# TensorE's order with P's quarters and G pieces in pairs, residual and choice moved, and gathers gated by VectorE in parts of 24, 24 and 16

## The chip, the cores and the metric

One core of one Trainium2 chip. The metric is the device time of one execution in microseconds (us); less is better. The kernel is a program with one hand-written instruction stream for each engine: TensorE (PE), VectorE (DVE), ScalarE (ACT), GpSimd (POOL) and SyncE (SP). The streams meet by semaphores alone.

## The reference

x has 64 sequences of 128 rows of 128 numbers; each sequence has a context of 77 rows of 96 numbers.

```python
def _L0_xattn_ref(query, context, w_q, w_kv, w_out, b_out):
    q = query @ w_q                                  # 16 heads of 64
    k, v = jnp.split(context @ w_kv, 2, axis=-1)
    ...
    scores = jnp.einsum('bhqd,bhkd->bhqk', q, k) * SCALE
    attn = jax.nn.softmax(scores, axis=-1)
    out = jnp.einsum('bhqk,bhkd->bhqd', attn, v)
    ...
    return out @ w_out + b_out

def _L0_ffn_ref(x, router_w, w1, w2, w3, sw1, sw2, sw3):
    logits = x2 @ router_w.T                         # 8 experts
    _, idx = jax.lax.top_k(jax.nn.softmax(logits, axis=-1), 2)
    rw = jnp.take_along_axis(logits, idx, axis=-1)   # the gates
    ...
    for e in range(E):
        h = jax.nn.silu(x2 @ w1[e].T) * (x2 @ w3[e].T)
        moe_out = moe_out + gate[:, e:e + 1] * (h @ w2[e].T)
    sh = jax.nn.silu(x2 @ sw1.T) * (x2 @ sw3.T)
    return moe_out + sh @ sw2.T                      # reshaped

x = x + xattn(layernorm(x), ctx)
x = x + ffn(layernorm(x))
```

## The kernel before

**Attention.** One sequence is worked on per slot. `slot(t)` stands in each engine's stream, for t from -4 to 64. In slot t TensorE makes the scores of sequence t (`scores`, line 1265, three blocks of 6, 6 and 4 heads, each in a bank of its own), its values (`values`), the product of P and V for sequence t - 1 (`pv`, lines 1321 to 1323), the output projection of sequence t - 2 (`project`, lines 1208 to 1210), and the transposes of later rows and the logits (`turn`). The scores need no separate q and k: G is a weight folded beforehand, times the context of a group of GB = 4 sequences. It is made for the next group while this one is used, four pieces per slot (`g_piece(0)` to `g_piece(3)`, three matmuls each, lines 1195 to 1197), copied by ScalarE (`g_out`, line 720).

P is the softmax's numerator. VectorE takes the maxima (`piece_max`, line 1029) and subtracts them (`piece_sub`, line 1039); ScalarE takes the exponentials. TensorE turns P in four quarters of four heads, `p_turn(c)` (line 1331), into two banks in turn. ScalarE copies a quarter rounded (`pt_high`, line 730), VectorE its remainder (`pt_low`, line 1070); `p_turn(c)` waits for `pt_low(c - 2)`. GpSimd makes the remainder of the heads' output (`O_low`, line 558), xb, x2 and xln. VectorE's `residual(t)` (line 907) adds the projection to the input; it waits for the projection of slot t and for `turn_out(t)`, ScalarE's copy of the bank behind it.

The order within a slot is written by hand. For TensorE: scores, values, G piece 0, pv, P quarter 0, G piece 1, quarter 1, G piece 2, project, turn, quarters 2 and 3, G piece 3. For VectorE: maxima 0 and 1, subtraction 0, residual of the slot before, maximum 2, subtractions 1 and 2, V's remainder, sums and products of the heads' output, choice and tables where the slot has them, pt_low(0) and (1), the moments, pt_low(2) and (3).

**Routing.** The choice of two experts for 8 sequences is cut into four pieces, `choose(c, k)` (CHOOSE_AT says in which slots; `best_of`, lines 939 to 941, opens two of them). GpSimd computes the places (`place`, slots of PLACE_AT) and scatters each row to its experts' places in DRAM (`scatter`, line 508, one indirect DMA per sequence and choice). VectorE makes the tables of a part in 12 pieces (`tables`, TAB_AT). SP clears the edges of each expert's stretch (line 384) and loads the rows.

**FFN.** It runs over NR = 44 routed steps of 512 rows (two pieces of 256, each with its expert) and then 16 shared steps. TensorE turns the rows (line 1378), multiplies into the hidden columns and out (lines 1439 and 1440, two steps behind, LAG = 2); VectorE makes the two hidden products (lines 1128 and 1135); ScalarE copies a routed result to ysb (line 809), SP stores it. The sequences are cut into three parts (PART, 16, 24 and 24 sequences); a part's steps (ROUTED, 12, 16 and 16) must all be stored before its results may be gathered. The parts have DRAM areas of their own.

**Gathers.** Round u (of 32) is quad u // 2 and choice u % 2: four indirect DMAs of GpSimd, one per sequence (`gather`, line 624), into a ring of YR = 8 buffers (called ctx_raw in the profile). Before a part's first round GpSimd waits for the stores of the part; before each round it waits for add u - 8. For the first GATED = 24 rounds GpSimd multiplies the rows by their gates (`gate_row`, line 634, two rounds behind the gather) and VectorE adds the round at once (line 1154). For the last 8 rounds VectorE multiplies and adds in one, sequence by sequence (line 1160). A planner (`add_at`, with SET_PACE and SET_AGE) picks the FFN loop in which VectorE's add of round u stands. `shared_add` (line 1145) adds the shared expert's result. GpSimd reaches its gathers after its last slots, with the scatters.

```python
PART = [16, 24, 24]
```

Of the kernel before, what the change touches and what calls it, by code (L numbers as in the profile page):

```python
# [9 lines left out]
GB = 4  # L10
# [18 lines left out]
CB = 8  # L29
NCH = NB // CB  # L30
PART = [16, 24, 24]
# [34 lines left out]
def program(nc, x_d, ctx_d, wq_d, wk_d, wv_d, wo_d, bo_d, rw_d, w1_d, w3_d, w2_d,  # L66
# [6 lines left out]
    with stack:  # L73
# [76 lines left out]
        with ExitStack() as phase_a:  # L150
            def early(name, shape, dt=F):
# [55 lines left out]
                 "d_pick p_base p_gate p_cg "  # L207
# [105 lines left out]
        SET_PACE, SET_AGE = 1.65, 5  # L313
        GATED = 24
# [143 lines left out]
        def _(pool):  # L458
# [168 lines left out]
            def gate_row(u, i):  # L627
                b, k = u // 2 * GB + i, u % 2
                if i == 0:
                    gathered(pool, u)  # L630
                    pool.wait_ge(s["d_gate"], b // CB + 1)
                col = k * CB + b % CB
                rows = Yr[:, u % YR, i * D:(i + 1) * D]
                pool.tensor_tensor(rows, rows, best[:, b // CB, col:col + 1].broadcast_to([128, D]),  # L634
                                   ALU.mult).then_inc(s["p_gate"], 1)

# [3 lines left out]
            GATE_AGE = 2  # L640
            for u in range(2 * NS + GATE_AGE):
                if u < 2 * NS:
                    p = batch_part(u // 2 * GB)
                    if u // 2 * GB == sum(PART[:p]) and u % 2 == 0:
                        for r in range(3):
                            pool.wait_ge(s[f"st_y{r}"], 16 * len(range(r, first_of(p + 1), 3)))
                        pool.wait_ge(s["d_posy"], p + 1)
                    wait(pool, "e_add", u - YR + 1)
                    if 0 < u < GATE_AGE:
                        gathered(pool, u - 1)  # L650
                for i in range(GB):
                    if u < 2 * NS:
                        gather(u, i)
                    if 0 <= u - GATE_AGE < GATED:
                        gate_row(u - GATE_AGE, i)

        @block.scalar
        def _(act):
# [35 lines left out]
            def slot(t):  # L694
# [52 lines left out]
                if now:  # L747
                    pt_high(0)
                if gon:
                    g_out(1)  # L750
                if now:
                    pt_high(1)
                if gon:
                    g_out(2)
# [4 lines left out]
                if now:  # L759
                    pt_high(2)  # L760
                if on(t - 4, 0, NB):
                    x2_high(t)
                if now:
                    pt_high(3)
                if on(t + 1, FIRST, NB - GB) and j == GB - 1:
                    context_high(t + 1)
                if gon:
                    g_out(3)
                if t == 0:
# [51 lines left out]
        def _(dve):  # L821
# [201 lines left out]
            def slot(t):  # L1023
# [51 lines left out]
                if on(t, 0, NB):  # L1075
                    piece_max(0); piece_max(1); piece_sub(0)
                if on(t, 3, LAST):
                    residual(t - 1)
                if on(t, 0, NB):
                    piece_max(2); piece_sub(1); piece_sub(2)  # L1080
                if on(t, 0, NB):
                    v_low(0); v_low(1)
                if on(t, 1, NB + 1):
                    sums(0); sums(1); normed(0); sums(2); normed(1); normed(2)
                for c, k in CHOOSE_AT.get(t, []):
                    choose(c, k)
                for p in range(NP):
                    if t in TAB_AT[p]:
                        tables(p, TAB_AT[p].index(t))
                if on(t, 0, NB):  # L1090
                    pt_low(0); pt_low(1)
# [11 lines left out]
                if on(t, 2, S_AMAX + 1):  # L1103
                    ffn_largest(t - 1)
                if t == S_AMAX + 1:
# [3 lines left out]
                if on(t, 0, NB):  # L1109
                    pt_low(2); pt_low(3)  # L1110
# [36 lines left out]
            def add_gathered(u):  # L1147
# [4 lines left out]
                if u < GATED:  # L1152
                    wait(dve, "p_gate", GB * (u + 1))
                    last = dve.tensor_tensor(X4(q), X4(q), Yr[:, u % YR, :], ALU.add)
                else:
                    gathered(dve, u)
# [358 lines left out]
```

## Time and profile before

| | |
|---|---|
| runs, us | 995.14, 997.15, 998.63; median 997.15 |
| profiled execution, us | 997.0; its span 995.1, granted clock of TensorE 0.976 |
| busy in the span, us | PE 934.2 (94%), DVE 820.4 (82%), ACT 637.7 (64%), POOL 743.6 (75%) |
| attention slots | start of the scores of slot 1 at 35.98, of slot 60 at 651.93 |
| FFN | TensorE's last matmul ends at 961.3 |

The span runs from the first to the last instruction of the profiled execution; the 1.9 us around it belong to the time but not to the profile. Times in rows are us from the span's start. "Busy" counts instructions of an engine; a DMA-issuing instruction of GpSimd is one, of SP it is told as SPq. Behind a row, a bracket gives the idle time of the engine just before it and what ended it.

### The profile page before, as it was taken

What the parts mean: (1) busy time and instruction counts of PE and PEld (TensorE: products, weight loads), DVE (VectorE), ACT (ScalarE), POOL (GpSimd) and SP (SyncE); (2) the same over time, 40 slices, a digit from 0 to 9 for tenths busy, and PEclk for the clock granted to TensorE, in tenths of its full rate; (3) what the DMA queues carried; (4) which work ended last, traced back from release to release, by engine and by line L of the source; (5) the groups of instructions that cost most, each with busy time, mean ns of one, the idle gap of its engine ahead of it and who ended that gap; (6) DMA issues with size and microseconds to landing.
All of it is one profiled execution on the core that took longest, in us unless ns stands there. A gap on an engine that the chain in (4) does not pass through costs nothing. (4 is left out here: it accounts for less than half of the span.)

```text
span 995.1 us, 29059 instructions
## 1 busy us (share of the span) xinstructions
PE 934.2 (94%) x9838; PEld 783.0 (79%) x9838; DVE 820.4 (82%) x1912; ACT 637.7 (64%) x1354; POOL 743.6 (75%) x1107
## 2 busy tenths in 40 slices
PE   7999999999999999999999999987799999999960
PEld 6688887887888878888888788875698999997750
DVE  4899989989999999999999999999466566565762
ACT  4677878987777777877777787765344444444310
POOL 4446556778788888878987888886854685888885
PEclk9999999999999999999999999999799999999985
DMA  9224344334343344432334333335456576668542
GB/s 263 66 48 84 78 101 109 96 75 89 93 96 81 60 87 63 71 76 62 77 87 91 80 66 73 76 79 129 106 147 189 164 190 172 171 168 168 128 148 76
DMA packets 224893, 106.55 MB, mean 107 GB/s; under 512 B 160704, under 2 KB 215520, under 8 KB 224000
## 3 DMA queue, kind: packets, MB, share of 16 engines
q1 hardware_dynamic: 216560, 87.91, 37.9%
q0 software_dynamic: 8192, 16.79, 6.6%
q8 instruction: 84, 1.38, 0.6%
q14 instruction: 57, 0.47, 0.2%
HBM read 38.59 MB, written 34.60 MB: 74 GB/s over the span
## 5 line engine op out<-in xcount | busy, mean ns | idle before, releaser
L558 POOL TENSOR_TENSOR O_lo<-O,O_hi 128x512 f16<-128x512 f32 x128 | 146.6, 1166 | 112.4 <-ACT O_hi L738 111.8
L1070 DVE TENSOR_TENSOR pt_lo<-Q,pt_hi 77x512 f16<-77x512 f32 x256 | 169.2, 683 | 26.4 <-ACT pt_hi L730 24.8
L730 ACT ACTIVATE pt_hi<-Q 77x512 f16<-77x512 f32 x256 | 150.4, 590 | 27.7 <-PE Q L1331 21.9
L508 POOL DMA_INDIRECT xs<-x2cat,pos x128 | 131.7, 1029 | 45.6 <-issue 43.0
L706 ACT ACTIVATE v_hi<-W,sc 77x512 f16<-77x512 f32 x128 | 87.7, 687 | 116.6 <-PE W L1197 116.1
L1331 PE MATMUL Q<-ident,P 128*77 128x128 f32 x1024 | 152.2, 278 | 8.8 <-DVE pt_lo L1070 7.7
L624 POOL DMA_INDIRECT ctx_raw<-ys,pos_y x128 | 127.2, 994 | 36.0 <-issue 24.5
L1265 PE MATMUL S<-G,xTm 128*128 128x462 f32 (+1 forms) x384 | 144.6, 512 | 0.4 <-ACT G L720 0.4
L1331 PEld LDWEIGHTS Q<-ident,P 128*77 128x77 f32 x1024 | 115.8, 147 | 14.8 <-issue 10.6
L1265 PEld LDWEIGHTS S<-G,xTm 128*128 128x128 f32 x384 | 69.8, 190 | 52.1 <-issue 43.0
L1029 DVE TENSOR_REDUCE top<-S 128x6 f32<-128x462 f32 (+1 forms) x192 | 107.1, 574 | 1.6 <-PE S L1265 1.4
L1321 PE MATMUL S<-v_hi,pt_hi 96*128 96x65 f16 x1024 | 103.5, 196 | 2.5 <-issue 1.5
L720 ACT ACTIVATE G<-W 128x308 f32<-128x308 f32 x252 | 104.9, 417 | 1.4 <-PE W L1197 1.4
L1039 DVE TENSOR_TENSOR P<-S,top 128x462 f32<-128x462 f32 (+1 forms) x192 | 104.9, 573 | 0.0
L1322 PE MATMUL S<-v_lo,pt_hi 96*128 96x65 f16 x1024 | 102.9, 193 | 0.0
L1321 PEld LDWEIGHTS S<-v_hi,pt_hi 96*128 96x128 f16 x1024 | 94.5, 97 | 10.2 <-DVE P L1039 2.8
L1323 PE MATMUL S<-v_hi,pt_lo 96*128 96x65 f16 x1024 | 102.5, 193 | 0.0
L1195 PE MATMUL W<-cg_hi,a_hi 96*128 96x308 f32 x252 | 96.7, 384 | 1.6 <-DVE X L907 1.6
L713 ACT ACTIVATE P<-P 128x462 f32<-128x462 f32 (+1 forms) x192 | 96.1, 534 | 0.8 <-DVE P L1039 0.7
L1323 PEld LDWEIGHTS S<-v_hi,pt_lo 96*128 96x128 f16 x1024 | 95.8, 97 | 0.0
L1322 PEld LDWEIGHTS S<-v_lo,pt_hi 96*128 96x128 f16 x1024 | 95.7, 99 | 0.0
L1208 PE MATMUL W<-wo_hi,OT_hi 128*128 128x128 f16 x512 | 90.8, 222 | 0.9 <-DMA OT_lo<-O_lo 0.9
(270 smaller groups left out, 2863.8 us busy)
## 6 DMA issues: line engine op xcount, KB each, us to landing
ys<-ysb SPq DMA_DIRECT2D x44, 256.0 KB
xg_early<-xs SPq DMA_DIRECT2D x60, 128.0 KB
xp<-x2cat SPq DMA_DIRECT2D x64, 64.0 KB, 1.6
y_out<-X SPq DMA_DIRECT2D x16, 256.0 KB
xg_late<-xs SPq DMA_DIRECT2D x28, 128.0 KB, 2.4
xs<-zero_in SPq DMA_DIRECT2D x24, 128.0 KB, 2.6
X<-x_in SPq DMA_DIRECT2D x9, 256.0 KB, 2.7
xs<-x2cat,pos POOLq DMA_INDIRECT x128, 3.1
```

The lines of the kernel that those rows point to most:

```text
L508: pool.indirect_dma_start(out=xs_d[batch_part(b)][:, :], out_offset=index(pos, b, k), in_=x2cat[:, b % RING, :], in_offset=None).then_inc( ...
L558: pool.tensor_tensor(O_lo[:, half_], O[:, (t + 1) % 2, half_], O_hi[:, half_], ALU.subtract).then_inc(s["p_Olo"], 1)
L624: pool.indirect_dma_start(out=Yr[:, u % YR, i * D:(i + 1) * D], out_offset=None, in_=ys_d[batch_part(b)][:, :], in_offset=index(pos_y, b, ...
L720: act.activation(G[:, half_ * GB:half_ * GB + GB, 4 * j + k, :], g_bank(t, k).rearrange("p (b n) -> p b n", b=GB), ACT.Copy).then_inc(s["a ...
L730: act.activation(pt_hi[0:NK, j % 2, c * 512:(c + 1) * 512], QB[q_bank(j, c)][0:NK, :], ACT.Copy).then_inc(s["a_PThi"], 1)
L1029: dve.tensor_reduce(top[:, j % 2, lo:hi], SB[p][:, 0:(hi - lo) * NK].rearrange("p (h k) -> p h k", k=NK), AX.X, ALU.max).then_inc(s["d_max ...
L1070: dve.tensor_tensor(pt_lo[0:NK, j % 2, c * 512:(c + 1) * 512], QB[q_bank(j, c)][0:NK, :], pt_hi[0:NK, j % 2, c * 512:(c + 1) * 512], ALU.s ...
L1265: pe.matmul(SB[p][:, 0:(hi - lo) * NK], xTm[:, j % 2, 0:NQ], G_flat[:, ds((half_ * GB + j) * HK + lo * NK, (hi - lo) * NK)], start=True, s ...
L1321: pe.matmul(out, ph, v_hi[:, b, h, :], start=True, stop=False)
L1322: pe.matmul(out, ph, v_lo[:, b, h, :], start=False, stop=False)
L1323: last = pe.matmul(out, pl, v_hi[:, b, h, :], start=False, stop=True)
L1331: last = pe.transpose(QB[q_bank(j, c)][0:NK, i * NQ:(i + 1) * NQ], P[:, j % 2, h * NK:(h + 1) * NK], ident[:, :])
```

## The change

- TensorE's slot: scores, values, G piece 0, pv, quarters 0 and 1, G pieces 1 and 2, project, G piece 3, turn, quarters 2 and 3.
- ScalarE's order goes with it: pt_high(0) and (1), g_out(1) and (2), O_high, turn_out, pt_high(2) and (3), the context's copy, g_out(3), x2_high.
- VectorE: `residual(t)` stands in its own slot t, just before pt_low(2), and no longer in the next slot between the subtractions; pt_low(2) and (3) come before `powers(2)` and `ffn_scales`; choice and tables come before the sums.
- New waits: the turns of the weights' maxima wait for residuals, and G's piece 0 waits for the maxima and the scales in two slots.
- PART is 24, 24 and 16, so ROUTED becomes 16, 16 and 12. The tables' slots go from 27 to 50, 51 to 70 and 73 to 84 to 35 to 58, 59 to 74 and 75 to 86.
- GpSimd multiplies no gathered rows; all 32 rounds are multiplied and added by VectorE in the way of the last 8. With SET_PACE 1.3 the planner puts the adds into the FFN loops 26, 27, 28, 30, 31, 32, 34, 35, 36, 38, 39, 40, 42, 43, 44, 46, 47, 48, 50, 51, 52, 53, 55, 56, 57, 59, 60, 61, 63, 64, 65 and 66.

```diff
--- before.py
+++ after.py
@@ -28,7 +28,7 @@
 NCH = NB // CB
-PART = [16, 24, 24]
+PART = [24, 24, 16]
 NP = len(PART)
@@ -310,8 +310,7 @@
 
-        SET_PACE, SET_AGE = 1.65, 5
-        GATED = 24
+        SET_PACE, SET_AGE = 1.3, 5
         add_at, free = [], 0.0
@@ -624,35 +623,18 @@
 
-            def gate_row(u, i):
-                b, k = u // 2 * GB + i, u % 2
-                if i == 0:
-                    gathered(pool, u)
-                    pool.wait_ge(s["d_gate"], b // CB + 1)
-                col = k * CB + b % CB
-                rows = Yr[:, u % YR, i * D:(i + 1) * D]
-                pool.tensor_tensor(rows, rows, best[:, b // CB, col:col + 1].broadcast_to([128, D]),
-                                   ALU.mult).then_inc(s["p_gate"], 1)
-
             for t in range(LAST + 1, TAIL + 1):
...
             pool.wait_ge(s["w2_done"], 1)
-            GATE_AGE = 2
-            for u in range(2 * NS + GATE_AGE):
-                if u < 2 * NS:
-                    p = batch_part(u // 2 * GB)
-                    if u // 2 * GB == sum(PART[:p]) and u % 2 == 0:
-                        for r in range(3):
-                            pool.wait_ge(s[f"st_y{r}"], 16 * len(range(r, first_of(p + 1), 3)))
-                        pool.wait_ge(s["d_posy"], p + 1)
-                    wait(pool, "e_add", u - YR + 1)
-                    if 0 < u < GATE_AGE:
-                        gathered(pool, u - 1)
+            for u in range(2 * NS):
+                p = batch_part(u // 2 * GB)
+                if u // 2 * GB == sum(PART[:p]) and u % 2 == 0:
+                    for r in range(3):
+                        pool.wait_ge(s[f"st_y{r}"], 16 * len(range(r, first_of(p + 1), 3)))
+                    pool.wait_ge(s["d_posy"], p + 1)
+                wait(pool, "e_add", u - YR + 1)
                 for i in range(GB):
-                    if u < 2 * NS:
-                        gather(u, i)
-                    if 0 <= u - GATE_AGE < GATED:
-                        gate_row(u - GATE_AGE, i)
+                    gather(u, i)
 
@@ -745,27 +727,21 @@
                 if now:
-                    pt_high(0)
+                    pt_high(0); pt_high(1)
                 if gon:
-                    g_out(1)
-                if now:
-                    pt_high(1)
-                if gon:
-                    g_out(2)
+                    g_out(1); g_out(2)
                 if old:
...
                 if now:
-                    pt_high(2)
-                if on(t - 4, 0, NB):
-                    x2_high(t)
-                if now:
-                    pt_high(3)
+                    pt_high(2); pt_high(3)
                 if on(t + 1, FIRST, NB - GB) and j == GB - 1:
...
                     g_out(3)
+                if on(t - 4, 0, NB):
+                    x2_high(t)
                 if t == 0:
@@ -1073,20 +1049,16 @@
                 if on(t, 0, NB):
-                    piece_max(0); piece_max(1); piece_sub(0)
-                if on(t, 3, LAST):
-                    residual(t - 1)
-                if on(t, 0, NB):
-                    piece_max(2); piece_sub(1); piece_sub(2)
+                    piece_max(0); piece_max(1); piece_sub(0); piece_max(2); piece_sub(1); piece_sub(2)
                 if on(t, 0, NB):
                     v_low(0); v_low(1)
-                if on(t, 1, NB + 1):
-                    sums(0); sums(1); normed(0); sums(2); normed(1); normed(2)
                 for c, k in CHOOSE_AT.get(t, []):
...
                         tables(p, TAB_AT[p].index(t))
+                if on(t, 1, NB + 1):
+                    sums(0); sums(1); normed(0); sums(2); normed(1); normed(2)
                 if on(t, 0, NB):
@@ -1102,12 +1074,14 @@
                     ffn_largest(t - 1)
+                if on(t, 2, LAST - 1):
+                    residual(t)
+                if on(t, 0, NB):
+                    pt_low(2); pt_low(3)
                 if t == S_AMAX + 1:
...
                     ffn_scales()
-                if on(t, 0, NB):
-                    pt_low(2); pt_low(3)
 
@@ -1149,16 +1123,12 @@
                 wait(dve, "e_add", u)
-                if u < GATED:
-                    wait(dve, "p_gate", GB * (u + 1))
-                    last = dve.tensor_tensor(X4(q), X4(q), Yr[:, u % YR, :], ALU.add)
-                else:
-                    gathered(dve, u)
-                    dve.wait_ge(s["d_gate"], q * GB // CB + 1)
-                    for i in range(GB):
-                        b, col = q * GB + i, u % 2 * CB + (q * GB + i) % CB
-                        last = dve.scalar_tensor_tensor(X[:, b, :], Yr[:, u % YR, i * D:(i + 1) * D], best[:, b // CB, col:col + 1],
-                                                        X[:, b, :], ALU.mult, ALU.add)
+                gathered(dve, u)
+                dve.wait_ge(s["d_gate"], q * GB // CB + 1)
+                for i in range(GB):
+                    b, col = q * GB + i, u % 2 * CB + (q * GB + i) % CB
+                    last = dve.scalar_tensor_tensor(X[:, b, :], Yr[:, u % YR, i * D:(i + 1) * D], best[:, b // CB, col:col + 1],
+                                                    X[:, b, :], ALU.mult, ALU.add)
                 last.then_inc(s["e_add"], 1)
@@ -1246,11 +1216,13 @@
                 wait(pe, "a_xT", turn_count(-1 if n == 1 else S_AMAX + 1))
+                wait(pe, "d_res", 0 if n == 1 else S_AMAX)
                 pe.transpose(WB[2][0:3, T_AMAX:T_AMAX + 128], of[:, 0:3], ident[:, :]).then_inc(s["m_turn"], 1)
...
                 wait(pe, "a_xT", turn_count(-1 if n == 1 else S_AMAX + 2))
+                wait(pe, "d_res", 0 if n == 1 else S_AMAX + 1)
                 pe.matmul(WB[2][:, T_POW:T_POW + 3], wide3[0:3, :], ident[0:3, 0:3], start=True, stop=True).then_inc(s["m_pow"], 1)
@@ -1287,6 +1259,10 @@
                             pe.wait_ge(s["scale_step"], 1)
+                        if t == S_AMAX + 2:
+                            pe.wait_ge(s["m_wide"], 2)
+                        if t == S_AMAX + 3:
+                            pe.wait_ge(s["f_step"], 1)
                         if t < 0:
@@ -1340,24 +1316,19 @@
                 if now:
-                    p_turn(0)
+                    p_turn(0); p_turn(1)
                 if gon:
-                    g_piece(1)
-                if now:
-                    p_turn(1)
-                if gon:
-                    g_piece(2)
+                    g_piece(1); g_piece(2)
                 if on(t, 2, LAST):
                     project(t)
+                if gon:
+                    g_piece(3)
                 if any(turns(t)):
...
                     amax_turn(1, am3, "amax_all")
-                if gon:
-                    g_piece(3)
-                if t == -1:
                     amax_spread(1)
```

## Rows read from the trace of the kernel before

**Rows 1.** The chain that ended last, shares of the span by line.
```profile
POOL ctx_raw L624 10%; POOL ctx_raw L634 3%; POOL xs L508 1%; PE W L1439 1%; PE W L1440 1%; PE Q L1378 1%; PE Q L1439 1%; PE S L1196 1%; PE S L1195 1%; PE Q L1440 1%; PE S L1197 1%; PE W L1197 1%; PE W L1195 1%; PE W L1196 1%; POOL O_lo L558 1%
```

**Rows 2.** Stretches: us, busy of PE, PEld, DVE, ACT, POOL, clock, DMA share, GB/s.
```profile
875.00:900.00 25.00, 25.00 (x237) 22.95 (x235) 14.48 (x21) 12.35 (x20) 22.36 (x31) 1.00 0.75 169
975.00:1000.00 25.00, 0.00 (x0) 0.00 (x0) 4.55 (x16) 0.00 (x0) 11.30 (x12) 0.56 0.20 55
```

**Rows 3.** Timeline of TensorE, attention: start us, us, line, operation, out<-in, count.
```profile
401.10 2.23 PE L1265 MATMUL S<-G,xTm 128*128 128x462 f32 x6
...
410.86 0.39 PE L1195 MATMUL W<-cg_hi,a_hi 96*128 96x308 f32 x1
411.08 0.30 PE L1196 MATMUL W<-cg_lo,a_hi 96*128 96x308 f32 x1
...
411.37 2.23 PE L1265 MATMUL S<-G,xTm 128*128 128x462 f32 x6
...
421.79 2.23 PE L1265 MATMUL S<-G,xTm 128*128 128x462 f32 x6
```

**Rows 4.** Timeline of VectorE, attention.
```profile
403.96 0.34 DVE L907 SCALAR_TENSOR_TENSOR X<-W,so,xb 128x128 f32<-128x128 f32 x1
...
411.33 1.37 DVE L1070 TENSOR_TENSOR pt_lo<-Q,pt_hi 77x512 f16<-77x512 f32 x2 [0.44 <-ACT pt_hi L730]
...
419.21 0.22 DVE L941 TENSOR_TENSOR eqs<-eqs,kc 128x64 f32<-128x64 f32 x1
...
669.64 1.16 DVE L941 TENSOR_TENSOR eqs<-eqs,kc 128x64 f32<-128x64 f32 x1
```

**Rows 5.** Timeline of GpSimd, gathers.
```profile
783.71 0.99 POOL L624 DMA_INDIRECT ctx_raw<-ys,pos_y  x1 [0.30 <-issue]
...
787.52 0.95 POOL L624 DMA_INDIRECT ctx_raw<-ys,pos_y  x1 [0.30 <-issue]
...
843.33 0.98 POOL L624 DMA_INDIRECT ctx_raw<-ys,pos_y  x1 [9.05 <-DMA ys<-ysb]
...
844.90 0.98 POOL L624 DMA_INDIRECT ctx_raw<-ys,pos_y  x1 [0.16 <-issue]
...
874.88 1.46 POOL L624 DMA_INDIRECT ctx_raw<-ys,pos_y  x1 [0.16 <-issue]
...
986.19 0.94 POOL L624 DMA_INDIRECT ctx_raw<-ys,pos_y  x1 [0.30 <-issue]
...
988.71 0.94 POOL L624 DMA_INDIRECT ctx_raw<-ys,pos_y  x1 [0.30 <-issue]
```

**Rows 6.** Timeline of ScalarE, the copies of the results of steps 26 and 27.
```profile
835.96 0.60 ACT L809 ACTIVATE ysb<-W 128x512 f32<-128x512 f32 x1 [1.75 <-PE W L1440]
...
840.16 0.60 ACT L809 ACTIVATE ysb<-Q 128x512 f32<-128x512 f32 x1 [1.75 <-PE Q L1440]
```

**Rows 7.** Timeline of VectorE, FFN and end.
```profile
874.80 0.68 DVE L1154 TENSOR_TENSOR X<-X,ctx_raw 128x512 f32<-128x512 f32 x1
...
961.69 0.75 DVE L1145 SCALAR_TENSOR_TENSOR X<-Q,fs,X 128x512 f32<-128x512 f32 x1 [0.44 <-PE Q L1440]
...
986.44 1.14 DVE L1160 SCALAR_TENSOR_TENSOR X<-ctx_raw,best,X 128x128 f32<-128x128 f32 x4 [4.00 <-DMA ctx_raw<-ys,pos_y]
...
991.44 1.14 DVE L1160 SCALAR_TENSOR_TENSOR X<-ctx_raw,best,X 128x128 f32<-128x128 f32 x4 [3.85 <-DMA ctx_raw<-ys,pos_y]
```

**Rows 8.** Timeline of SP's queue, two clears of edges.
```profile
750.23 1.29 SPq L384 DMA_DIRECT2D xs<-zero_in  x2
```

**Rows 9.** Timeline of ScalarE, attention.
```profile
401.56 0.45 ACT L664 ACTIVATE cg_hi<-ctx_raw 96x308 fp32r<-96x308 f32 x1
401.91 0.42 ACT L720 ACTIVATE G<-W 128x308 f32<-128x308 f32 x1
...
410.70 0.59 ACT L730 ACTIVATE pt_hi<-Q 77x512 f16<-77x512 f32 x1
```

**Rows 10.** Timeline of GpSimd, attention's end.
```profile
669.56 2.27 POOL L558 TENSOR_TENSOR O_lo<-O,O_hi 128x512 f16<-128x512 f32 x2 [0.75 <-ACT O_hi L738]
```

More of the change, by code:

```diff
@@ L206, in program @@
                  "p_ve p_rstd p_xb p_xln p_x2f p_x2lo p_lg p_M p_pos p_step p_Olo "
-                 "d_pick p_base p_gate p_cg "
+                 "d_pick p_base p_cg "
                  "f_T e_T f_C f_A f_B f_y e_hC e_hA e_X e_add g_sC g_sA g_y "
```

## The prediction

> **What bounds the kernel now.** I read the chain of waits first, then the busy time by stretch, then the timeline of one engine at a time where the change touches it. In the chain the gathers of line 624 on GpSimd have by far the largest share of any line, 10% of the span, and the products between them, line 634, the next [rows 1]. In the last 25 us TensorE does nothing while GpSimd still works; in the stretch from 875 on TensorE is full and VectorE has 10 us to spare in 25 [rows 2]. So there are two bounds, one behind the other: TensorE until its last matmul, then GpSimd's queue of gathers. In the attention, slots of TensorE follow each other without a hole: a plain slot takes 411.37 - 401.10 = 10.27, one with a piece of the choice 421.79 - 411.37 = 10.42 [rows 3]. VectorE is close behind: in the plain slot it idles only 0.44 before pt_low(2) [rows 4].
>
> All times below are set against the profiled execution: span 995.1, 997.0 with what lies around it; the median of the runs, 997.15, is the same.
>
> **Gathers: the large term.** While GpSimd multiplies between gathers, one gather follows another after 1.57 (843.33 to 844.90); without products after 1.26 (986.19 to 988.71 is two) [rows 5]. Before, part 1 was released at 843.33, after 9.05 of waiting for the store of its last step; all 96 gathers of the parts 1 and 2 then ran in one queue to 988.71 [rows 5]. The result of step 27, the last of part 1, was copied at 840.16, and steps lie 840.16 - 835.96 = 4.20 apart [rows 6]; from copy to release is 3.17.
>
> Now the parts end with the steps 15, 31 and 43. Part 0 is released at 840.16 - 12 x 4.20 + 3.17 = 792.9; GpSimd is through with its scatters by then (the first gather of before began at 783.71 [rows 5]). 48 gathers of 1.26 end at 853.4. Part 1 is released 4 steps later than before, at 843.33 + 16.8 = 860.1, so GpSimd stands idle for 6.7; 48 more end at 920.6. Part 2's last result is there by 840.16 + 16 x 4.20 + 3.17 = 910.5, so nothing is waited for, and 32 gathers end at 960.9. The last lands 2.73 after its issue (988.71 to the product at 991.44 [rows 5, 7]): 963.6. The ring of eight holds nothing up: round 20 would start at 900.4 and needs add 12, which the planner puts into loop 42, at 840.16 + 12 x 4.20 = 890.6.
>
> VectorE takes the 96 products that GpSimd loses. A round's four cost 1.14 where one add of 0.68 stood [rows 7]. It has room in every loop [rows 2], the planned adds come some 20 us behind the landings, and what is queued behind an add, the two hidden products, has more than a loop until TensorE asks for its buffer. I cost this at nothing; uncovered, 24 rounds would cost 24 x (1.14 - 0.68) = 11 [rows 7]. The last shared add ends at 961.69 + 0.75 = 962.4 [rows 7]; the rounds 28 to 31 come behind it, 4 x 1.14 = 4.6, which gives 967.0. From the last product's end, 992.58, to the end of the span is 2.5 today [rows 7]. The end comes to 969.5, **a gain of 25.6**. At the end VectorE's adds are late next, not GpSimd.
>
> The tables of parts 1 and 2 and the clearing of edges move with the parts. Two clears hold SP's queue for 1.29 [rows 8] in a loop of 4.20, in as many loops as before, and the rows that wait for them are loaded three loops ahead. Taken as nothing; between -1.3 and +1.3 for each of four loops.
>
> **TensorE's order: 0.** The same matmuls run. A G piece behind quarters opens with a matmul that holds the engine 0.22 (410.86 to 411.08); the other two share 0.29 until the scores begin at 411.37 [rows 3]. Pairing saves one such opening, 0.22 - 0.14 = 0.08. G's piece 3 now opens behind the projection, for which there is no row: between no extra and 0.22 more. Over 60 slots that is -5 to +13. The nearest row is the opening behind the quarters, saved once and paid once: 0.
>
> **P's last quarters directly before the next scores.** The length of piece 3 goes from between them, 411.37 - 410.86 = 0.51 [rows 3]. So pt_high(2), pt_low(2) and the next maxima come 0.51 later against TensorE. Against this the residual, 0.34 at 403.96 [rows 4], leaves the way between the maxima and the subtractions, and fills the idle 0.44. I find the last subtraction about 0.2 before the product with V that needs its bank: no stall, **0**, with the whole 0.51 as the bad end. New waits lie in the slots 10 to 12: the turn of the weights' maxima waits for a residual, and G's piece 0 for the maxima and the scales, with the rest of TensorE's slot queued behind it. VectorE gives the same instructions in another order there; taken as 0, at worst 0.51 in each of three slots, 1.5. ScalarE's x2_high goes behind G's copy; GpSimd's x2_low waits for it, and the scatters need that slots later: 0.
>
> **G's copy in every fourth slot: +3.** The first slot of a group needs all of G, so its third block of scores waits for g_out(3) of the slot before, which stands behind the context's copy (401.56, then 401.91 to 402.33, that is 1.23 after the scores began [rows 3, 9]). Now pt_high(2) starts 0.67 - 0.51 = 0.16 before the scores [rows 3, 9]; two quarters of about 0.5, the context's 0.35 and G's 0.42 end at 1.6. The third block starts at about three quarters of the scores' 2.1, at 1.55, and must load its weights first. 15 slots at 0.2 are 3; at best 0, at worst the whole shift of 0.36, 5.4.
>
> **The choice before the sums: -2.** The three instructions of a piece, the last at 419.21 [rows 4], stand before pt_low(1), on which p_turn(3) waits; this is the 0.15 by which that slot is longer. p_turn(3) now comes 0.51 later, so the wait should go. 24 such slots hold 3.6; I take half. At best -3.6. At worst each piece now meets GpSimd's reading: at 669.64 the choice's line 941 took 1.16, beside O_low on GpSimd, which began at 669.56 [rows 4, 10]; at 419.21 the same line took 0.22 [rows 4]. The meeting cost 0.94, and 24 of them would be +23.
>
> **Slots 61 to 63: -3.** There G is over, VectorE is the bound, and each has such a meeting, 0.94. With the choice ahead of the sums, O_low comes after it: 3 x 0.94 = 2.8. At worst 0.
>
> **Sum**: 0 + 0 + 3 - 2 - 3 - 25.6 = -27.6; 997.0 - 27.6 = 969.
>
> **Rivals.**
> *The pitch stays at 1.57*, because it is set by the transfers under TensorE's load and not by products. Then the 80 gathers after 860.1 end at 985.7, and 2.7 + 1.1 + 2.5 give a span of 992.0; with the small terms' -2 and the 1.9 around the span it is 992. For it: the 1.26 was read after TensorE's end, when nothing else moves. Against it: under TensorE's load the first four gathers, from 783.71 to 787.52, stand 1.27 apart [rows 5], before any product.
>
> *Products in the gathers' way, slower.* Place: from 825 on, every gather has about one VectorE product beside it, both of whose inputs lie in SBUF. The gather at 874.88 took 1.46 instead of 0.98 [rows 5], 0.48 more, beside an add of VectorE at 874.80 [rows 7]. 80 gathers of the last stretch would then end 38.4 later, at 999.3, and the span 2.7 + 1.1 + 2.5 behind that, at 1005.6; with the -2 and the 1.9 it is 1005. It decides from (995.1 - 965.2) / 80 = 0.37 a gather on, where the gain is eaten up. Against it: beside the products at 986.44 [rows 7] the gather at 986.19 took 0.94 [rows 5], and few gathers of before are stretched. The Trainium skill, page SBUF — State Buffer, section Who interferes with whom, says that a VectorE instruction with two SBUF inputs and a GpSimd instruction that reads SBUF exclude each other, whichever issued first holding the ports to its end. By that rule every product could hold up a gather, and the time would be this rival's 1005. The tail's 0.94 speaks against it at this pace.
>
> *The choice meets GpSimd in 24 slots*: 23 instead of -2, 994. For it: GpSimd makes x2, xb and xln where the choice now stands. Against: its hits of before are with O_low.
>
> *The late quarters stall the product with V*: 60 x 0.51 = 31, so 1000. Against: VectorE's idle 0.44 and the residual's 0.34 make up for them.
>
> **How the numbers follow.** The forecast, with its small terms anywhere within their bounds, has 0.80; the pitch 0.04, the products in the way 0.04, the choice 0.07, the late quarters 0.05. 969 is the likeliest. The range takes the order's bounds in part and half of the choice's: from 957 to 986, which leaves out most of the rivals, and holds 0.8. A measurement of this kernel can tell 0.3%, 3 us, from no change. Faster by more: the forecast, the pitch, and the choice, 0.91. Within: half of the late quarters, rounded up, 0.03. Slower: the products and the rest, 0.06.
>
> **What would show it.** Right: gathers 1.25 to 1.30 apart throughout, from about 791 to 959; TensorE's last matmul near 960, the end of the span 8 after it; plain slots of 10.2 to 10.35; choice slots no longer than 10.4; the first slot of each group 0.2 longer. Wrong: gathers of over 1.2 beside products, idle time of TensorE before line 1321, a choice instruction of over 0.5, or VectorE waiting for a gather before TensorE has ended.

## The result and the profile after

The changed kernel takes 967.52 us (median of 8 runs, 965.24 to 968.84), the kernel before in the same comparison 997.56: a ratio of 0.9695 [0.9681, 0.9709], 30.0 us less. The forecast was 969.0. The profiled execution has a span of 965.2; it took 966.96. I read it in the order of the prediction: the bound, the gathers, the end, the attention.

From the busy times of the page (first part), after:

```profile
PE 931.7 (97%) x9838; PEld 789.3 (82%) x9838; DVE 826.8 (86%) x1984; ACT 637.5 (66%) x1354; POOL 699.5 (72%) x1011
```

TensorE has nearly the same busy time as before in a span 30 shorter. GpSimd has 96 instructions less, the products. In the busy time by stretch (columns as in [rows 2]) GpSimd is no longer full, VectorE has taken the work, and the last 25 us hold TensorE's end:

```profile
875.00:900.00 25.00, 25.00 (x224) 22.15 (x222) 16.77 (x36) 12.48 (x20) 19.08 (x20) 1.00 0.90 178
940.00:965.00 25.00, 17.12 (x126) 13.84 (x124) 19.69 (x48) 4.66 (x8) 12.70 (x14) 0.95 0.46 154
```

The gathers, first in the view by line (ns: shortest, median, longest, and the first and last start), then in the timeline of GpSimd (answers to [rows 5]):

```profile
L623 POOL DMA_INDIRECT ctx_raw<-ys,pos_y x128: 941/947/1072, 788.6 to 955.7; - x128
```

```profile
788.59 0.98 POOL L623 DMA_INDIRECT ctx_raw<-ys,pos_y  x1 [9.01 <-DMA ys<-ysb]
...
847.61 0.94 POOL L623 DMA_INDIRECT ctx_raw<-ys,pos_y  x1 [0.30 <-issue]
856.28 0.94 POOL L623 DMA_INDIRECT ctx_raw<-ys,pos_y  x1 [7.73 <-DMA ys<-ysb]
...
955.72 0.95 POOL L623 DMA_INDIRECT ctx_raw<-ys,pos_y  x1 [0.31 <-issue]
```

Each part is released by the store of its last step, GpSimd idles 7.73 before part 1 (forecast 6.7), and the 80 gathers behind it start (955.72 - 856.28) / 79 = 1.26 apart. Not one of the 128 takes over 1.07, though VectorE makes its 128 products in the same stretch. Eight take 1.03 to 1.07, and each of them began while a product was running; one is this, with the products beside it in VectorE's timeline:

```profile
954.35 1.06 POOL L623 DMA_INDIRECT ctx_raw<-ys,pos_y  x1 [0.30 <-issue]
```

```profile
954.25 1.13 DVE L1130 SCALAR_TENSOR_TENSOR X<-ctx_raw,best,X 128x128 f32<-128x128 f32 x4
```

At the end, in VectorE's timeline (answers to [rows 7]), four rounds of products stand behind the last shared add, as forecast:

```profile
957.16 0.75 DVE L1119 SCALAR_TENSOR_TENSOR X<-Q,fs,X 128x512 f32<-128x512 f32 x1
957.83 4.82 DVE L1130 SCALAR_TENSOR_TENSOR X<-ctx_raw,best,X 128x128 f32<-128x128 f32 x16
```

In TensorE's timeline of the attention (answers to [rows 3]) a plain slot is 10.26, a group's first slot 10.36:

```profile
305.81 2.24 PE L1237 MATMUL S<-G,xTm 128*128 128x462 f32 x6
316.07 2.34 PE L1237 MATMUL S<-G,xTm 128*128 128x462 f32 x6
326.43 2.24 PE L1237 MATMUL S<-G,xTm 128*128 128x462 f32 x6
```

Five slots with a piece of the choice got longer (22, 29, 37, 45 and 54, to between 10.78 and 11.04); most others came down to between 10.25 and 10.36. In VectorE's and GpSimd's timelines of the first of them, from 253.34 to 264.27, 10.93, line 935 takes 0.74, where the shortest of it is 0.23:

```profile
260.04 0.74 DVE L935 SCALAR_TENSOR_TENSOR rest<-pk,lgc 128x64 f32<-128x64 f32 x1
```

```profile
259.48 0.79 POOL L529 TENSOR_SCALAR x2f<-X,mv,rstd 128x128 f32<-128x128 f32 x1
260.25 0.45 POOL L584 TENSOR_TENSOR xb<-X,bo 128x128 f32<-128x128 f32 x1
```

The attention, taken from the scores of slot 1 to those of slot 63, went from 647.95 to 644.83; the copy of step 0's result, 724.25 before, is at 719.62.

### The profile page after: what moved, and what is told of

Same layout as the page of the kernel before. It is cut to its first block and busy times, and to the rows that moved or that the text cites. A ratio compares the mean times of both kernels' runs of the same rounds, so it can differ in the third digit from the quotient of the medians.

```text
span 965.2 us, 29010 instructions
## 1 busy us (share of the span) xinstructions
PE 931.7 (97%) x9838; PEld 789.3 (82%) x9838; DVE 826.8 (86%) x1984; ACT 637.5 (66%) x1354; POOL 699.5 (72%) x1011
## 5 line engine op out<-in xcount | busy, mean ns | idle before, releaser
L1046 DVE TENSOR_TENSOR pt_lo<-Q,pt_hi 77x512 f16<-77x512 f32 x256 | 163.8, 680 | 11.8 <-ACT pt_hi L712 10.5
L623 POOL DMA_INDIRECT ctx_raw<-ys,pos_y x128 | 121.9, 953 | 55.2 <-issue 37.8
L712 ACT ACTIVATE pt_hi<-Q 77x512 f16<-77x512 f32 x256 | 139.2, 589 | 16.0 <-PE Q L1307 5.6
L1307 PE MATMUL Q<-ident,P 128*77 128x128 f32 x1024 | 139.9, 278 | 7.7 <-DVE pt_lo L1046 6.8
L1307 PEld LDWEIGHTS Q<-ident,P 128*77 128x77 f32 x1024 | 111.7, 148 | 11.1 <-issue 9.7
L1237 PEld LDWEIGHTS S<-G,xTm 128*128 128x128 f32 x384 | 67.0, 191 | 53.4 <-issue 36.8
L1005 DVE TENSOR_REDUCE top<-S 128x6 f32<-128x462 f32 (+1 forms) x192 | 104.8, 572 | 0.5 <-PE S L1237 0.4
L1297 PEld LDWEIGHTS S<-v_hi,pt_hi 96*128 96x128 f16 x1024 | 94.5, 97 | 10.3 <-DVE P L1015 3.1
L702 ACT ACTIVATE G<-W 128x308 f32<-128x308 f32 x252 | 99.5, 422 | 1.4 <-PE W L1167 1.4
L1179 PE MATMUL W<-wo_lo,OT_hi 128*128 128x128 f16 x512 | 90.2, 220 | 0.0
```

Of the source, the lines that this page charges most:

```text
L623: pool.indirect_dma_start(out=Yr[:, u % YR, i * D:(i + 1) * D], out_offset=None, in_=ys_d[batch_part(b)][:, :], in_offset=index(pos_y, b, ...
L712: act.activation(pt_hi[0:NK, j % 2, c * 512:(c + 1) * 512], QB[q_bank(j, c)][0:NK, :], ACT.Copy).then_inc(s["a_PThi"], 1)
L1005: dve.tensor_reduce(top[:, j % 2, lo:hi], SB[p][:, 0:(hi - lo) * NK].rearrange("p (h k) -> p h k", k=NK), AX.X, ALU.max).then_inc(s["d_max ...
L1046: dve.tensor_tensor(pt_lo[0:NK, j % 2, c * 512:(c + 1) * 512], QB[q_bank(j, c)][0:NK, :], pt_hi[0:NK, j % 2, c * 512:(c + 1) * 512], ALU.s ...
L1237: pe.matmul(SB[p][:, 0:(hi - lo) * NK], xTm[:, j % 2, 0:NQ], G_flat[:, ds((half_ * GB + j) * HK + lo * NK, (hi - lo) * NK)], start=True, s ...
L1297: pe.matmul(out, ph, v_hi[:, b, h, :], start=True, stop=False)
```

## The experiments

Ratios are to the kernel before, with their 95% intervals; "attention" is the time from the scores of slot 1 to those of slot 63 in the trace of a run. A difference of less than 0.003 between two ratios is not told apart.

**The two halves of the change.** `attn_only` is the changed kernel with everything of the gathers as before, `gathers_only` the kernel before with everything of the gathers as changed.

```diff
 attn_only
-PART = [24, 24, 16]
+PART = [16, 24, 24]
-        SET_PACE, SET_AGE = 1.3, 5
+        SET_PACE, SET_AGE = 1.65, 5
+        GATED = 24
...
+                    if 0 <= u - GATE_AGE < GATED:
+                        gate_row(u - GATE_AGE, i)
```

Expected of `attn_only`: 

> The changed attention with the parts, gathers, products and planner of before. My theory (the attention brings the first routed result 4.6 us earlier, 719.62 against 724.25, and the queue of gathers only moves with it): 997.5 - 4.6 = 993, ratio 0.995 to 0.996, gathers still 1.57 apart beside products. As the prediction put it (the attention's terms sum to -2): 995.5. Rival, the attention's order is what brings the gain: 975 or less.

Expected of `gathers_only`: 

> The attention of before with the parts of 24, 24 and 16, no products on GpSimd and the new planner. My theory (the two halves add up): 967.5 + 4.6 = 972, TensorE's last matmul at 961, gathers 1.25 apart. By the prediction's term alone 997 - 25.6 = 971.5. Rival, attention and gathers help each other: 980 or more.

Measured: `attn_only` 993.69, 0.9964 [0.9951, 0.9977]; `gathers_only` 971.30, 0.9741 [0.9726, 0.9755]. The gathers alone bring 0.0259 x 997.05 = 25.8, the attention alone 3.6; together 29.4 against 30.0 measured. The halves add up. The rivals of both runs fall.

**Parts against products.** `old_parts` takes back only the parts, `old_gates` only the products and, with them, the planner's pace.

```diff
 old_parts
-PART = [24, 24, 16]
+PART = [16, 24, 24]
...
 old_gates
-        SET_PACE, SET_AGE = 1.3, 5
+        SET_PACE, SET_AGE = 1.65, 5
+        GATED = 24
...
+                if u < GATED:
+                    wait(dve, "p_gate", GB * (u + 1))
+                    last = dve.tensor_tensor(X4(q), X4(q), Yr[:, u % YR, :], ALU.add)
```

Expected of `old_parts`: 

> The changed kernel with the parts of before, 16, 24 and 24; no products on GpSimd. My theory (the products in the queue cost the time, the parts next to nothing): part 1 released at 838.7, 96 gathers of 1.254 end at 959, the last lands at 961.7, the last products end at 963, 967 to 969 in all. Rival, the new parts bring a good share because GpSimd starts each part sooner or idles less: 975 or more.

Expected of `old_gates`: 

> The changed kernel with the products of the first 24 rounds back on GpSimd and the old planner, parts 24, 24 and 16. My theory: gathers 1.57 to 1.6 apart for 24 rounds, from 788.6 without a pause to 941, then 32 of 1.26; the last starts at 980, 988 in all. Rival, the parts bring the gain: 972 or less.

Measured: `old_parts` 973.15, 0.9759 [0.9745, 0.9774]; `old_gates` 993.79, 0.9965 [0.9952, 0.9979]. With the products back, nothing is left of the gain of the gathers, whatever the parts: 0.9965 is the 0.9964 of `attn_only`. GpSimd's timeline of `old_gates` shows the pitch of before, 1.57:

```profile
889.09 0.98 POOL L624 DMA_INDIRECT ctx_raw<-ys,pos_y  x1 [0.16 <-issue]
890.09 0.41 POOL L634 TENSOR_TENSOR ctx_raw<-ctx_raw,best 128x128 f32<-128x128 f32 x1
890.66 0.98 POOL L624 DMA_INDIRECT ctx_raw<-ys,pos_y  x1 [0.16 <-issue]
```

`old_gates` was 5.8 slower than I expected; its first gather began at 790.92 instead of 788.59, and the pitch over the first 96 was 1.62.

`old_parts` was between my theory and its rival: the old parts cost 0.0064, some 6 us, once the products are gone. GpSimd's timeline of `old_parts` shows a stop that I had not seen:

```profile
897.30 0.95 POOL L623 DMA_INDIRECT ctx_raw<-ys,pos_y  x1 [0.30 <-issue]
904.61 0.95 POOL L623 DMA_INDIRECT ctx_raw<-ys,pos_y  x1 [6.37 <-issue]
...
963.65 0.95 POOL L623 DMA_INDIRECT ctx_raw<-ys,pos_y  x1 [0.30 <-issue]
```

I took it for the ring of eight buffers and tried that with earlier adds:

```diff
 old_parts_age2 (against old_parts)
-        SET_PACE, SET_AGE = 1.3, 5
+        SET_PACE, SET_AGE = 1.3, 2
```

Expected of `old_parts_age2`: 

> The changed kernel with parts of 16, 24 and 24 and the adds three loops earlier. My theory (the old parts lost 5.6 because the ring of eight was full: round 20's gathers waited for an add planned too late, and not by the release of the parts): the queue runs from 838.2 without a stop, last gather at 957.5, 966 to 968. Rival, the old parts themselves cost the time: 972 or more.

Measured: 973.56, 0.9760 [0.9746, 0.9773]. The theory fell. The stop is still there, and now its row names what ended it, a store of results:

```profile
905.53 0.94 POOL L623 DMA_INDIRECT ctx_raw<-ys,pos_y  x1 [6.30 <-DMA ys<-ysb]
```

It is the 81st gather, the first of part 2 (two for each of 16 + 24 sequences). With the products gone the queue catches up with the release of the last part, and in the old parts 48 gathers of 1.26 come behind that release; in the new ones 32, and these find their results stored. So the products were the cost, and the parts decide only how much of it comes back. (The planner's pace was not taken back by itself; the pitch of 1.57 has GpSimd's product of 0.41 in it.)

**The attention, one part undone at a time.** In `order_back` TensorE and ScalarE have the order of before, in `residual_back` VectorE's residual stands in the next slot again, in `choice_back` choice and tables stand behind the sums, in `powers_back` pt_low(2) and (3) stand behind the powers.

```diff
 residual_back
-                    piece_max(0); piece_max(1); piece_sub(0); piece_max(2); piece_sub(1); piece_sub(2)
+                    piece_max(0); piece_max(1); piece_sub(0)
+                if on(t, 3, LAST):
+                    residual(t - 1)
+                if on(t, 0, NB):
+                    piece_max(2); piece_sub(1); piece_sub(2)
...
-                if on(t, 2, LAST - 1):
-                    residual(t)
...
-                wait(pe, "d_res", 0 if n == 1 else S_AMAX)
...
 order_back (ScalarE's copies go with it)
-                    p_turn(0); p_turn(1)
+                    p_turn(0)
                 if gon:
-                    g_piece(1); g_piece(2)
+                    g_piece(1)
...
-                if gon:
-                    g_piece(3)
                 if any(turns(t)):
                     turn(t)
                 if now:
                     p_turn(2); p_turn(3)
...
+                if gon:
+                    g_piece(3)
...
 powers_back
-                if on(t, 0, NB):
-                    pt_low(2); pt_low(3)
                 if t == S_AMAX + 1:
                     powers(2)
                 if t == S_AMAX + 2:
                     ffn_scales()
+                if on(t, 0, NB):
+                    pt_low(2); pt_low(3)
```

The edit of `choice_back` is the one shown below for `order_choice_back`, made in the changed kernel.

Expected of `order_back`: 

> The changed kernel with TensorE's and ScalarE's order of before; residual, choice, parts and products as changed. My theory (a group of four plain slots took 41.53 against 41.60 before, 15 such groups): the order is worth 1, so 968.5, plain slots back at 10.30, the first slot of a group back from 10.36. As the prediction put it (order 0, G's copy +3): 964.5. Rival, the late quarters need the other moves and the order is the source of the attention's 4.6: 972.

Expected of `residual_back`: 

> The changed kernel with the residual in the next slot again, between the subtractions (and the weights' maxima without their wait for it). My theory (the product with V starts 0.33 to 0.5 behind the subtraction that it needs, and the residual takes 0.26 of that): 967 to 970, plain slots still 10.25. Rival, as the prediction's rival of late quarters has it (the residual's move is what makes room): stalls of 0.2 to 0.5 a slot before line 1297's products, 978 or more.

Expected of `choice_back`: 

> The changed kernel with choice and tables behind the sums again. My theory (four choice slots cost 0.68 over plain ones as changed and 0.60 before, but the last slots lose their meeting with O_low): 0 in the middle, slots 61 to 63 each back to 11.2, +3 in all, 970.5. As the prediction put it (-2 and -3 undone): 972.5. Rival, the choice first meets GpSimd's normalisation and is a loss: 965 or less.

Expected of `powers_back`: 

> The changed kernel with pt_low(2) and (3) behind powers(2) and ffn_scales again. My theory (slots 11 to 13 fell by 1.25 together because VectorE no longer waits there with P's quarters behind it): 968.7, these slots longer by 0.6 each. Rival, those slots fell for the order of TensorE or the new waits: 967.5, slots as changed.

Measured: `order_back` 965.23, 0.9703 [0.9686, 0.9720]; `residual_back` 988.69, 0.9923 [0.9911, 0.9936]; `choice_back` 978.30, 0.9814 [0.9796, 0.9831]; `powers_back` 967.78, 0.9713 [0.9700, 0.9725].

Beside the moved residual and the moved choice, the order brings nothing that the time shows; the attention of `order_back` is 643.25 against 644.83, and its rival fell. `powers_back` is not told apart from the changed kernel, and its slots 11 to 13 take 32.38 against 32.21 as changed and 33.46 before, so my theory on these slots fell. In `residual_back` they take 34.02: it is the residual's move that shortened them.

`residual_back` fell out 20 above my theory; the rival holds in its size, but not in its place. Its plain slot is 10.69, and TensorE's timeline shows where: not before the product with V, as I had looked, but at G's piece 0.

```profile
389.57 2.24 PE L1237 MATMUL S<-G,xTm 128*128 128x462 f32 x6
...
393.40 0.38 PE L1167 MATMUL W<-cg_hi,a_hi 96*128 96x308 f32 x1 [0.21 <-DVE X L883]
...
400.26 2.24 PE L1237 MATMUL S<-G,xTm 128*128 128x462 f32 x6
```

```profile
392.81 0.34 DVE L883 SCALAR_TENSOR_TENSOR X<-W,so,xb 128x128 f32<-128x128 f32 x1
```

`g_piece(0)` writes the bank in which the projection still stands, so it waits for the residual that reads it (`d_res`). The residual stood behind the maxima; with P's quarters late the maxima are late, the residual is late, and TensorE waits. The residual begins 392.81 - 389.57 = 3.24 after the scores here, against 403.96 - 401.10 = 2.86 before [rows 3, 4].

In `choice_back` the theory of 3 was too small, the rival (a gain) fell. The slots 24, 40, 44, 48 and 56 took 12.8 to 13.6. VectorE's, GpSimd's and TensorE's timelines of the first of them:

```profile
281.02 3.03 DVE L940 TENSOR_SCALAR best<-best,fs 128x16 f32<-128x16 f32 x1
283.97 1.27 DVE L1046 TENSOR_TENSOR pt_lo<-Q,pt_hi 77x512 f16<-77x512 f32 x2
```

```profile
280.58 0.79 POOL L529 TENSOR_SCALAR x2f<-X,mv,rstd 128x128 f32<-128x128 f32 x1
281.34 0.45 POOL L584 TENSOR_TENSOR xb<-X,bo 128x128 f32<-128x128 f32 x1
281.75 2.27 POOL L557 TENSOR_TENSOR O_lo<-O,O_hi 128x512 f16<-128x512 f32 x2
```

```profile
284.79 1.53 PE L1307 MATMUL Q<-ident,P 128*77 128x128 f32 x6 [2.12 <-DVE pt_lo L1046]
```

The last instruction of a choice, 16 numbers wide, lasts through four instructions of GpSimd and ends with the last of them; pt_low waits behind it, and TensorE waits 2.12 for pt_low. In four of the five slots it is this instruction, 3.03 each time; in slot 44 it is one of the tables, 2.88.

**The same parts under TensorE's order of before**, which tells whether they need each other. `order_residual_back` is `order_back` with the edit of `residual_back`.

```diff
 order_choice_back (against order_back)
+                if on(t, 1, NB + 1):
+                    sums(0); sums(1); normed(0); sums(2); normed(1); normed(2)
                 for c, k in CHOOSE_AT.get(t, []):
                     choose(c, k)
...
                         tables(p, TAB_AT[p].index(t))
-                if on(t, 1, NB + 1):
-                    sums(0); sums(1); normed(0); sums(2); normed(1); normed(2)
```

Expected of `order_residual_back`: 

> TensorE's order of before and the residual in the next slot between the subtractions; choice, parts and products as changed. My theory (G's piece 0 waits for the residual; in the old order the maxima start 0.35 sooner after the scores, so 0.26 of slack is left): plain slots 10.3, only slots 11 to 13 longer by 1.3 together, 966.5 to 968.5. Rival, the residual's move is worth its 21 in either order: 976 or more.

Expected of `order_choice_back`: 

> TensorE's order of before and choice and tables behind the sums; residual, parts and products as changed. My theory (the 3 us of an instruction of the choice beside O_low come from where it falls in the changed order): no such instruction before slot 60, 966 to 969 with the meetings of slots 61 to 63. Rival, the choice behind the sums costs its 11 in either order: 974 or more.

Measured: `order_residual_back` 979.19, 0.9817 [0.9803, 0.9830], attention 657.26; `order_choice_back` 961.79, 0.9638 [0.9619, 0.9658], attention 638.17. The first is where its rival put it; its plain slots took 10.3, as my theory had them, but those with a piece of the choice 11.0. The second beats both kernels, and by more than I expected, since the choice is better off where it was. TensorE's timeline of its slot 22, with a piece of the choice, 10.22; and the same slot of `order_back`, 10.98:

```profile
250.18 2.24 PE L1243 MATMUL S<-G,xTm 128*128 128x462 f32 x6
...
260.40 1.98 PE L1243 MATMUL S<-G,xTm 128*128 128x462 f32 x5
```

```profile
250.16 2.23 PE L1243 MATMUL S<-G,xTm 128*128 128x462 f32 x6
...
261.14 2.24 PE L1243 MATMUL S<-G,xTm 128*128 128x462 f32 x6
```

So with the new gathers, by attention and ratio:

| order | residual | choice | attention | ratio | run |
|---|---|---|---|---|---|
| before | before | before | 648.66 | 0.9741 | gathers_only |
| before | moved | before | 638.17 | 0.9638 | order_choice_back |
| before | before | moved | 657.26 | 0.9817 | order_residual_back |
| before | moved | moved | 643.25 | 0.9703 | order_back |
| changed | moved | moved | 644.83 | 0.9695 | as changed |
| changed | moved | before | 661.30 | 0.9814 | choice_back |
| changed | before | moved | 666.63 | 0.9923 | residual_back |

(In `gathers_only` the powers too stand as before.) What a move is worth depends on the two others. The residual's brings 10 of attention with order and choice as before, 14 with the choice moved and 22 with the order changed too. The choice's costs 5 on top of the residual's under the old order (6.5 by the ratios); with TensorE's changed order it is needed, because there the old place of the choice costs 16 (12 by the ratios; the execution of `choice_back` in the trace was 3.8 above its median). And the order, which is worth nothing beside the two other moves, costs 9 with the residual alone unmoved and 23 with the choice alone unmoved (11 and 17.5 by the ratios). The changed order with neither of them moved was not run.

**Earlier adds.**

```diff
 order_back_age2 (against order_back)
-        SET_PACE, SET_AGE = 1.3, 5
+        SET_PACE, SET_AGE = 1.3, 2
```

Expected: 

> TensorE's and ScalarE's order of before, all else as changed, and each add of a gathered round three FFN loops earlier (the planner's age 2 for 5). My theory (at the end four rounds of products stand behind the last shared add although their rows landed 3 to 14.5 us before; only the last round must wait for its landing): the end comes 2.5 earlier, 962.7 to 963. Rival, VectorE's earlier products hold up the hidden products and TensorE: steps over 4.20, 966 or more.

Measured: 963.99, 0.9666 [0.9653, 0.9679], 3.7 less than `order_back` by the ratios, so the rival fell. Behind the last shared add there are now two rounds instead of four, and the span after that add's start is 5.5 instead of the 8.0 of the changed kernel:

```profile
954.26 0.75 DVE L1125 SCALAR_TENSOR_TENSOR X<-Q,fs,X 128x512 f32<-128x512 f32 x1
954.93 2.36 DVE L1136 SCALAR_TENSOR_TENSOR X<-ctx_raw,best,X 128x128 f32<-128x128 f32 x8
```

Earlier adds together with `order_choice_back` were not tried.

## Why the prediction was right, and where it was not

*Gathers, -25.6.* Measured alone -25.8, by the mechanism forecast: pitch 1.26, release by the stores, the idle time before part 1, four rounds behind the last shared add. The pitch's rival is out (1.26 under TensorE's load). The rival of products in the gathers' way is out in its size, not in its kind: the eight gathers of 1.03 to 1.07 were held by a product, but that is 0.1 each and 0.8 in all, where I had priced 38. What I had not said is that the parts and the products don't share the gain: the products carry it, and the new parts add some 6 only once these are gone.

*VectorE takes 96 products: 0.* Right: the routed steps are still (873.41 - 856.62) / 4 = 4.20 apart by ScalarE's copies of the steps 32 and 36:

```profile
856.62 0.60 ACT L785 ACTIVATE ysb<-W 128x512 f32<-128x512 f32 x1 [1.75 <-PE W L1411]
...
873.41 0.60 ACT L785 ACTIVATE ysb<-W 128x512 f32<-128x512 f32 x1 [1.75 <-PE W L1411]
```

*Tables and SP's clears: 0.* From the copy of step 0 to that of step 16 it is 69.5 against 69.3 before.

*TensorE's order 0, G's copy +3.* Right beside the two other moves: there the order gives nothing in the time, and the group's first slot is 10.36 where `order_back` has 10.21, 0.15 x 15 = 2.2. Against a plain slot of the same kernel it is 0.10, half of the 0.2 that was taken; the working had 2.1 for the scores, where the rows have 2.23 [rows 3]. That the order costs 9 to 23 of attention when one of the two is taken back, the sum did not have.

*P's last quarters: 0.* This step failed in its reason. I weighed the residual as 0.34 of VectorE's time, and asked only whether the product with V would wait. Its worth is another: TensorE's G piece 0 waits for it. Before, TensorE's timeline shows it idle there in the slots 11 and 12:

```profile
142.26 0.38 PE L1195 MATMUL W<-cg_hi,a_hi 96*128 96x308 f32 x1 [0.63 <-DVE X L907]
...
154.23 0.38 PE L1195 MATMUL W<-cg_hi,a_hi 96*128 96x308 f32 x1 [1.01 <-DVE X L907]
```

By the move alone a plain slot goes from 10.30 to 10.21 and one with a piece of the choice from 10.42 [rows 3] to 10.22. In the plain slot the 0.09 lies ahead of the second matmul of G's piece 0. The first two matmuls of it, in the kernel before and then in `order_choice_back`:

```profile
404.56 0.36 PE L1195 MATMUL W<-cg_hi,a_hi 96*128 96x308 f32 x1
404.77 0.30 PE L1196 MATMUL W<-cg_lo,a_hi 96*128 96x308 f32 x1
```

```profile
253.65 0.30 PE L1171 MATMUL W<-cg_hi,a_hi 96*128 96x308 f32 x1
253.79 0.31 PE L1172 MATMUL W<-cg_lo,a_hi 96*128 96x308 f32 x1
```

The opening takes 0.21 and then 0.14, close to the two prices, 0.22 and 0.14, that the order's term set on an opening. No row shows idle time there, so that this too is the wait for the residual is argued from its place. Moved into its own slot the residual is done in time. Of the 10 that this gives between `gathers_only` and `order_choice_back`, and that the sum had not, 7 lie ahead of that second matmul, 2 of them in the slots 11 and 12; the rest lies behind it, most of it in slots with a piece of the choice. With the changed order and without the move the price is near the rival's of the late quarters, +21 against 31, but it is paid at G's piece 0 and not before the product with V.

*Choice -2, slots 61 to 63 -3.* The first has neither its size nor its reason. In the kernel as changed the move gains far more than 2, 12 by the ratio of `choice_back`, because in its old place the last instruction of a choice meets O_low; under the old order it has the wrong sign, 638.17 to 643.25, a loss of 5. The rival in which the choice meets GpSimd is real, at a smaller price: five pieces take 0.5 more in one of their instructions, where it had 24 with 0.94. The slots 61 to 63 are right in size: 1.3 up to the scores of 63, and the way from there to step 0's result, in which slot 63 lies, fell from 40.32 to 38.55; together 3.1.

So the attention's terms, -2 in sum, measured -3.6 alone, but that nearness is luck. It hides terms of opposite sign: taken one after the other from `gathers_only`, the residual gives -10.5, the choice +5.1 and the order +1.6 of attention. The 969 stands on the gathers' term, which was right for its reason.

Of the signs that were named, the gathers' distance, TensorE's last matmul (957.1) and the end 8.0 after it came as forecast. A group's first slot was 0.10 longer than a plain one, where 0.2 was forecast. One sign of being wrong came too, a choice instruction of over 0.5, in the five slots above 10.4.

## What to carry to other kernels

A cheap product between two DMA issues costs its time on every issue of that queue: before moving it, see which engine has room and whether the queue is what ends last. When an instruction is moved, list who waits for it, not only what it holds up on its own engine: a reader of a bank holds the next writer of that bank, often a TensorE matmul far away in the code. And undo the parts of a change one at a time and in pairs: here one part was a gain, one a loss, and the loss was needed only because of a third, which gained nothing in the three pairings that were run. With the old gathers replaced, the fastest attention measured is the one in which the residual moved, with the powers, and choice and order stayed.

## What the runs showed of the hardware

A small instruction of VectorE can last as long as GpSimd has instructions one behind the other. In `choice_back` one of 16 numbers took 3.03 in four slots, beside four of GpSimd, and ended with the last; its shortest is 0.23. In the kernel before, the same instruction took 0.72 to 0.80 in five slots, beside the first two of these four. As changed, instructions of the choice took 0.74 to 0.75 instead of 0.23 beside two. The Trainium skill, page SBUF — State Buffer, section Who interferes with whom, says that a tensor_scalar in a two-port mode contends with GpSimd, that a VectorE instruction with two inputs in SBUF contends with a GpSimd instruction that reads SBUF, and that the loser blocks fully; these rows agree, though none shows in which mode the tensor_scalar of 16 numbers ran.

A gather is held as well, but only at its start. In the kernel before, 7 of the 128 took 1.25 to 1.48 (874.88 in [rows 5] is one), as changed 8 took 1.03 to 1.07. All 15 began while an add or a product of VectorE was under way, and ended 0.81 to 0.86 after that one's end: the gather of 874.88 ended 0.86 after the add of 874.80 [rows 5, 7], that of 954.35 ended 0.82 after the first of the four products from 954.25. Every other gather took 0.94 to 0.99, also those during which such an instruction began; some that began just behind one were not held either. So the rival's meeting happens, but a product of 0.34 that has begun ahead of the gather can only hold it for what is left of these 0.34. The same section of the Trainium skill infers that a tensor_tensor takes only the read side of what is shared, while GpSimd's building of descriptors needs the write side; that an add which began behind a gather's start left it at 0.99 or less agrees with that. What a gather needs at its start, where the adds held it, no run here shows.
